# A diagonal LSTM on one core: background work in finer shares, and the packed form of a step up to 170 columns

**Trace summary.** The page is one execution under the profiler, slowest core; times in us unless marked ns, Lnnn a source line. Parts: engine busy times, 40 slices in busy tenths (PEclk is TensorE's granted clock), DMA queues, the critical chain, the costliest instruction groups (busy, mean ns, idle before and its releaser), DMA issues.

```text
span 1198.1 us, 22839 instructions
## 1 busy us (share of the span) xinstructions
PE 1049.5 (88%) x9380; PEld 728.3 (61%) x9380; DVE 987.9 (82%) x2375; ACT 644.5 (54%) x1266; POOL 13.4 (1%) x13
## 2 busy tenths in 40 slices
PE   1003778899999999999999999999999999999886
PEld 0003767888776665555444444555566678898886
DVE  8797888888888888878787778787877888888886
ACT  2001456666665656555554555555566666666654
POOL 3000000000000000000000000000000000000000
PEclk9555999999999999999999999999999999999998
DMA  9982121222212221211111111112111112111110
GB/s 368 408 315 99 54 77 59 67 75 85 90 54 75 87 88 61 100 66 66 66 66 67 66 64 64 60 60 91 57 65 73 56 49 76 67 58 50 53 43 29
DMA packets 28472, 107.14 MB, mean 89 GB/s; under 512 B 4048, under 2 KB 6736, under 8 KB 27344
## 3 DMA queue, kind: packets, MB, share of 16 engines
q1 hardware_dynamic: 28368, 105.69, 24.3%
HBM read 70.06 MB, written 35.62 MB: 88 GB/s over the span
## 4 chain that ended last, share of the span: by engine, by line
PE 59%; DVE 29%; issue 6%; ACT 4%; DMA 1%; SPq 0%; POOLq 0%; POOL 0%; DVEq 0%
PE gate L596 26%; PE gate L582 19%; PE gate L602 7%; PE gate L600 7%; DVE fio L383 4%; DVE x_norm L350 4%; ACT cell_g L487 4%; DVE cell_g L385 4%; DVE h_hi L398 3%; DVE h_lo L405 3%; DVE stats L283 3%; DVE h_out L403 2%; DVE x_lo L357 2%; DVE x_raw L423 2%; DMA bias_in<-in_b_ss 1%
## 5 line engine op out<-in xcount | busy, mean ns | idle before, releaser
L596 PE MATMUL gate<-h_hi,w_t 128*128 128x24 f16 (+31 forms) x4032 | 556.0, 275 | 45.3 <-DVE h_hi L398 25.6
L478 ACT ACTIVATE fio<-gate,bias,down 128x160 f32<-128x160 f32 (+29 forms) x576 | 333.9, 613 | 209.0 <-PE gate L602 207.8
L596 PEld LDWEIGHTS gate<-h_hi,w_t 128*128 128x128 f16 x4032 | 321.0, 98 | 194.7 <-DVE h_hi L398 34.7
L582 PE MATMUL gate<-x_hi,w_t 128*128 128x16 f16 (+32 forms) x2032 | 353.4, 274 | 0.0
L582 PE MATMUL gate<-x_lo,w_t 128*128 128x16 f16 (+32 forms) x1016 | 265.4, 274 | 0.0
L600 PE MATMUL gate<-h_lo,w_t 128*128 128x24 f16 (+31 forms) x1008 | 247.9, 275 | 0.0
L602 PE MATMUL gate<-h_lo,w_t 128*128 128x24 f16 (+31 forms) x1008 | 247.5, 275 | 0.0
L383 DVE TENSOR_TENSOR fio<-fio,cell_g 128x32 f32<-128x32 f32 (+32 forms) x254 | 175.7, 692 | 58.7 <-ACT cell_g L478 53.3
L582 PEld LDWEIGHTS gate<-x_hi,w_t 128*128 128x128 f16 x2032 | 177.6, 98 | 66.9
L487 ACT ACTIVATE cell_g<-cell_g 128x16 f32<-128x16 f32 (+32 forms) x254 | 106.3, 418 | 202.5 <-DVE cell_g L385 201.3
L398 DVE TENSOR_TENSOR h_hi<-fio,cell_g 128x16 f16<-128x16 f32 (+32 forms) x254 | 108.9, 429 | 118.8 <-ACT cell_g L487 118.8
(11 more groups left out here) (57 smaller groups left out, 278.8 us busy)
## 6 DMA issues: line engine op xcount, KB each, us to landing
stage<-in_x SPq DMA_DIRECT2D x64, 512.0 KB, 9.4
x_raw<-in_x_diag SPq DMA_DIRECT2D x4, 1024.0 KB, 4.8
out_diag<-x_raw SPq DMA_DIRECT2D x4, 1024.0 KB, 3.9
x_raw<-in_x_diag SPq DMA_DIRECT2D x4, 960.0 KB, 4.8
out_diag<-x_raw SPq DMA_DIRECT2D x4, 960.0 KB, 4.1
x_raw<-in_x_diag SPq DMA_DIRECT2D x4, 896.0 KB, 4.5
out_diag<-x_raw SPq DMA_DIRECT2D x4, 896.0 KB, 4.2
x_raw<-in_x_diag SPq DMA_DIRECT2D x4, 832.0 KB, 4.4
```

The lines of the kernel that those rows point to most:

```text
L478: last = nc.scalar.activation(out, banks[c][g][:, 0:n], func, bias=bias[:, g:g + 1], scale=down[:, 0:1])
L582: last = nc.tensor.matmul(out[g][:, 0:m], w_t[:, l, g, IS, :], moving, start=not small(t) and number == 0, stop=t == 0 and number == 2, sk ...
L596: nc.tensor.matmul(out[g], w_t[:, l, g, part, :], h_hi[:, c, a + shift:a + shift + n], start=False, stop=False, skip_group_check=True)
```

**Timings so far.**

| | before |
|---|---|
| median of 3 runs | 1200.25 us (1199.95 to 1200.72) |
| the profiled execution, its own time | 1199.98 us |
| its span, first to last instruction | 1198.1 us |
| matmuls busy | 1049.5 us, 88% |
| VectorE busy | 987.9 us, 82% |
| ScalarE busy | 644.5 us, 54% |
| mean granted TensorE clock | 0.957 |

**Computes.**

```python
i_s = jnp.einsum('oi,bihw->bohw', w_is, skew(x)) + b_is
def step(carry, ist):
    h, c = carry
    h_shift = jnp.pad(h, ((0, 0), (0, 0), (1, 0)))[:, :, :-1]
    gates = ist + w_ss[:, :, 0] @ h_shift + w_ss[:, :, 1] @ h + b_ss   # as einsums
    o, f, ig = sigmoid(gates[:, :3 * C]) in thirds
    g = tanh(gates[:, 3 * C:])
    c_new = f * c + ig * g
    h_new = o * tanh(c_new)
    return (h_new, c_new), h_new
x = x + unskew(scan(step) over the 127 diagonals of i_s)     # the conv is given _gn(x)
```

**Change tried.**

- `shares`: a wide block's background work is done in three shares (3, 3 and 2 images) in place of two, a narrow block's in two (4 and 4) in place of one.
- `normalise` becomes `normalise_first` and `normalise_rest`. The first stands between `cell_update` and `hidden`, that is, ahead of VectorE's wait for the tanh of the cell: one image of a wide share, or the subtraction of a narrow one. The rest stands where `normalise` stood.
- `SLOT` = 170: diagonals 15 to 20 and 106 to 110 go over to the packed form, 22 units in all. `one_add` asks that the first and the last diagonal of a block be packed; with it blocks 4 and 27 add x once instead of four times.
- A fourth staging buffer, which lies in chain 1's first two x buffers; chain 1's first loads go to another buffer or wait until it has been read (`x_buffer`). The first statistics instruction of the second eight images goes into unit (0,0) ahead of `hidden`.
- `STORED_EARLY`, `CLOSE`, `WAIT` and `SCALAR_STATS` are settings at values that leave the order of the units and the place of the statistics as they were; the code for them is cut here.

```diff
-STAGES = 3
+STAGES = 4
-SLOT = 128
+SLOT = 170
...
 def shares(k):
-    return 1 if k == 0 or BLOCKS[k][3] <= NARROW else 2
+    if k == 0:
+        return 1
+    return 2 if narrow(k) else 3
...
-    each = B // shares(k + 1)
-    return i, i * each, each
+    bounds = [-(-B * part // shares(k + 1)) for part in range(shares(k + 1) + 1)]
+    return i, bounds[i], bounds[i + 1] - bounds[i]
+
+def one_add(k):
+    t0, n, _, _ = BLOCKS[k]
+    return small(t0) and small(t0 + n - 1)
 def adds_to(k):
-    return sum(1 if small(t0 + n - 1) else n for t0, n, _, _ in BLOCKS[:k + 1])
+    return sum(1 if one_add(j) else BLOCKS[j][1] for j in range(k + 1))
...
+            whole = stage[:, j] if j < STAGES - 1 else x_raw[:, 1, 0:2].rearrange("p k n -> p (k n)")
...
+        def x_buffer(c, k):
+            return (k + 2 * c) % XBUF
...
             def load(c, k):
-                j = k % XBUF
+                j = x_buffer(c, k)
+                if c == 1 and j < 2 and k < XBUF:
+                    sp.wait_ge(s_stage_read[STAGES - 1], CHUNKS * (NB // STAGES))
...
+            def normalise_first(c, k, part, first, count):
+                dve.wait_ge(s_x[c][x_buffer(c, k)], 16 * (k // XBUF + 1))
+                if narrow(k):
+                    src, dst = images_of(c, k, first, count)
+                    nc.vector.tensor_tensor(dst, src, each(c, k, mean, first, count), ALU.subtract).then_inc(
+                        s_centred[c], 1)
+                    centred[c] += 1
+                else:
+                    normalise_image(c, k, first)
+
+            def normalise_rest(c, k, part, first, count):
+                if narrow(k):
+                    _, dst = images_of(c, k, first, count)
+                    dve.wait_ge(s_centred[c], centred[c])
+                    nc.vector.tensor_tensor(dst, dst, each(c, k, rstd, first, count), ALU.mult).then_inc(s_norm[c], 1)
+                    return
+                for b in range(first + 1, first + count):
+                    last = normalise_image(c, k, b)
+                last.then_inc(s_norm[c], 1)
...
                 cell_update(u, c, t)
+                for n in chunks[:1]:
+                    chunk_stats(n)
+                if share:
+                    normalise_first(c, k + 1, *share)
                 hidden(u, c, t)
                 add_x(c, t)
                 if u > 0:
-                    before, (k, i) = UNITS[u - 1][0], place(UNITS[u - 1][1])
-                    if share_at(k, i):
-                        split_low(before, k + 1, *share_at(k, i))
-                k, i = place(t)
-                if share_at(k, i):
-                    normalise(c, k + 1, *share_at(k, i)[1:])
-                if u < LEAD:
-                    for m in range(B + u * B // LEAD, B + (u + 1) * B // LEAD):
-                        image_stats(m)
+                    before, (kb, ib) = UNITS[u - 1][0], place(UNITS[u - 1][1])
+                    if share_at(kb, ib):
+                        split_low(before, kb + 1, *share_at(kb, ib))
+                if share:
+                    normalise_rest(c, k + 1, *share)
+                for n in chunks[1:]:
+                    chunk_stats(n)
```

More of the change, by code:

```diff
@@ L83, in plan_units @@
 def plan_units():
[L85 to L88, removed]
+    units, t = [(0, t) for t in range(LEAD)], 0
+    for t0 in range(LEAD, STEPS):
+        units.append((0, t0))
+        for _ in range(2 if t0 - t > CLOSE and t0 >= LEAD + WAIT else 1):
+            units.append((1, t))
+            t += 1
+    return units + [(1, t1) for t1 in range(t, STEPS)]
 UNITS = plan_units()
@@ L95, with narrow @@
     LARGE.append(LARGE[-1] + (not small(_t)))
+VECTOR_STATS = [m for m in range(NB) if m not in SCALAR_STATS]
+def narrow(k):
+    return BLOCKS[k][3] <= NARROW
 def shares(k):
-    return 1 if k == 0 or BLOCKS[k][3] <= NARROW else 2
+    if k == 0:
+        return 1
+    return 2 if narrow(k) else 3
 def shares_to(k):
@@ L263, in _ @@
                 for j in range(XBUF):
[L264 removed]
+                    sp.wait_ge(s_store[c][j], 16 * sum(x_buffer(c, k) == j for k in range(NBLK)))
         @block.vector
@@ L345, in normalise @@
                     dve.wait_ge(s_centred[c], centred[c])
-                    nc.vector.tensor_tensor(dst, dst, each(rstd), ALU.mult).then_inc(s_norm[c], 1)
+                    nc.vector.tensor_tensor(dst, dst, each(c, k, rstd, first, count), ALU.mult).then_inc(s_norm[c], 1)
                     return
-                for b in range(first, first + count):
-                    m = c * B + b
-                    last = nc.vector.tensor_scalar(dst[:, :, :, b], src[:, :, :, b], mean[:, m:m + 1],
-                                                   rstd[:, m:m + 1], ALU.subtract, ALU.mult)
+                for b in range(first + 1, first + count):
+                    last = normalise_image(c, k, b)
@@ L413, in add_x @@
                 t0, n, _, _ = BLOCKS[k]
-                here = x_raw[:, c, k % XBUF]
-                if not small(t0 + n - 1):
+                here = x_raw[:, c, x_buffer(c, k)]
+                if not one_add(k):
                     m = pixels(t)
@@ L440, in _ @@
                     start(1)
+                chunks = range(early + late * u // LEAD, early + late * (u + 1) // LEAD) if u < LEAD else range(0)
+                k, i = place(t)
+                share = share_at(k, i)
                 cell_update(u, c, t)
+                for n in chunks[:1]:
+                    chunk_stats(n)
+                if share:
+                    normalise_first(c, k + 1, *share)
                 hidden(u, c, t)
@@ L497, in _ @@
                            banks[0][3][:].bitcast(F16)[:, 0:G * C]).then_inc(s_wready, 1)
+            early = 2 * PIECES * sum(m < B for m in SCALAR_STATS)
+            late = 2 * PIECES * len(SCALAR_STATS) - early
+            for n in range(early):
+                stats_piece(n)
             split_high(0, 0, 0, 0, B)
@@ L510, in _ @@
                 tanh_cell(u, c, t)
+                if u < LEAD:
+                    for n in range(early + late * u // LEAD, early + late * (u + 1) // LEAD):
+                        stats_piece(n)
         @block.gpsimd
```

119 lines of the change are left out of this document (85 added, 34 removed).

**Predicted.** It took TensorE to bound the middle and VectorE plus one hole a unit the small blocks. Gains of 11.0 rising, 1.0 in block 8, 7.2 falling and 0.6 sum to 19.8 us: 1200.25 to 1180.4, own range 1177 to 1184.

**Outcome.** The edit saved 1.6% of the run time.

| | before | after |
| --- | --- | --- |
| median, us | 1200.32 (4 runs beside it) | 1181.51 (4 runs, 1181.33 to 1181.83) |
| ratio | 1 | 0.9843 [0.9826, 0.9861] |
| profiled execution, us | 1199.98 | 1181.44 |
| its span, us | 1198.1 | 1179.6 |

The account below looks back on a forecast made before the run.

Parts of the forecast that it names:

- What bounds the kernel: TensorE bounds the middle, blocks 9 to 23, which gain nothing; VectorE's instructions plus one hole a unit bound the small blocks.
- TensorE has headroom: Rival, 3%: blocks 8 to 23 save 1.9 to 2.3 us each as well, some 31 more, giving 1149 us.
- One image in the hole: Wide blocks: one image's normalisation per share fits VectorE's wait ahead of h_hi, freeing its full time, 0.275 us at 96 elements.
- the hole can't be used: Rival, 4%: tanh lengthens or the instruction ahead of h_hi costs its time anyway; 1202 us, no change.
- Thirds in place of halves: Wide blocks: three images in holes for an extra low part of 0.07 us; gains 1.42 to 1.78 us in blocks 3 to 7.
- Narrow blocks: Each half's subtraction goes into a hole: blocks 0 to 2 gain 2.7 us, blocks 27 to 30 have 1.16, 0.90, 0.64, 0.36.
- Blocks 8 to 11: Where TensorE takes over: only the matmuls' idle time in block 8 can go, 1.0 us; nothing from block 9.
- The packed form: Diagonals 15 to 20 and 106 to 110: worth 0.4 us, in the lightest units only; costs four more matmuls a unit.
- one addition a block: Blocks 4 and 27 add x once in place of four times: 0.14 us a chain, 0.3 a block.
- late: Rival, 12%: packed reads start VectorE late, so blocks 4, 5, 26 and 27 give nothing; 6.2 us less, 1186.6.
- light units gain more: Rival, 5%: two reads fewer shorten the product, sum, tanh, gate-read ring by 0.3 us; 4 us more, 1176.
- The last third too late: Rival, 6%: TensorE waits for the last share's low part, 1.3 us at 30 starts in blocks 9 to 23; 1219.

Follow-up runs that it names:

- the one at 1169.54: Changed kernel with wide shares of 4, 2, 2 images, low part moved into empty holes, and falling-side narrow blocks in one share again: 1169.54 us.
- the second experiment: Changed kernel with normalise_first put back directly ahead of normalise_rest, behind the addition; all else as changed: 1207.52 us, ratio 1.0061.
- even shares: Changed kernel with wide shares of 4, 2 and 2 images in place of 3, 3 and 2, nothing else: 1178.85 us, ratio 0.9821.
- the seventh experiment: Changed kernel with old shares and SLOT = 128, leaving only the placement ahead of h_hi and the staging: 1183.40 us, ratio 0.9862.
- the third experiment: Changed kernel with SLOT = 128 again, undoing the packed form and the single addition of blocks 4 and 27: 1181.79 us, ratio 0.9847.

**Where the prediction held, and where its terms missed.**

*What bounds the kernel* held. Blocks 12 to 22 agree with the kernel before to 0.01 us each, and none of the faster kernels moved them, the one at 1169.54 included. The rival by which TensorE has headroom there is out. That nothing would move from block 9 on was too simple: blocks 8 to 11 shift against each other while TensorE takes over. The Trainium skill ("Perfetto Trace Analysis", Identifying the Most-Contended Engine) has one read two measures for TensorE, the work done against the peak (MFU) and the busy share of weight loads. The prediction took only the second, 74% in block 9 before and after, where TensorE is never idle. The first would have agreed with the spacing of matmul starts: in block 13, 288 matmuls of 436 columns on average are 52.4 us at 2.4 GHz, by my estimate, of the 53.07 us that the block lasts.

*One image in the hole* held, with its size where the shares are even: blocks 5, 6 and 7 then gain 1.74, 1.79 and 1.81 for 1.60, 1.69 and 1.78. The idle time ahead of h_hi fell by 57 us over the program, also where TensorE is the bound and it is worth nothing; the second experiment priced the placement at 26.0 us, and it alone turns the change from slower to faster. The rival "the hole can't be used" is refuted by both.

*Thirds in place of halves* is the step that failed in its size: "the extra one costs 0.07". I took the price of 384 elements in rows of four and scaled it by elements; rows of three are shown with 4.5 ns each instead of 3.1. For both chains of block 7 the term was 2 x 0.07 = 0.14 us. The low parts went from 2.68 to 3.36 us, so it measured 0.68; with even shares it is 0.10. That is why my gains grew from 1.60 to 1.78 over blocks 5 to 7 while the measured ones, in the windows of the earlier trace rows, shrank from 1.40 to 1.32. The even shares give back 2.7 us. On ScalarE "costs nothing" held as far as can be seen, although its copy of 768 elements grew from 826 to 1342 ns: with the even shares the copies shrink too, and the two can't be told apart in that run.

*Narrow blocks* held on both sides, once the windows keep their shares together: 2.66 for my 2.7 in blocks 0 to 2, and 3.43 in blocks 27 to 30, where I had 3.1. With `SLOT` = 128, where no addition moves, blocks 27 and 28 to 30 gain 1.18 and 1.89 for 1.2 and 1.9. What I never priced is the whole share with its subtraction in the hole. It gains more than halves on the falling side (2.77 in blocks 28 to 30 of the seventh experiment, 1.89 in the third, which differ in the shares alone), and less on the rising side (2.39 against 2.67 in blocks 0 to 2). The holes are one reason: blocks 1 and 28 both prepare 384 elements, and their eight units have 2.2 us and 2.9 us of holes, 0.28 and 0.36 us each. A subtraction of 384 elements, 0.55 us long, needs 0.37. That is an argument from these traces; no run changed the hole alone.

*Blocks 8 to 11* gained 1.75 in place of 1.0. *Blocks 24 to 26* gained 3.10 in place of 4.1, and 3.79 with even shares, so 0.7 of that is the rows of three; in block 24 TensorE has no idle time left (29.49 of 29.49). *Block 27* is almost all TensorE's, as forecast (19.61 of 19.79 us busy).

*The packed form* and *one addition a block* stand in the sum with 0.4 and 0.6, and the third experiment takes out both: 0.3 in the medians, 0.75 by blocks. By blocks 0.58 of it lies in blocks 4, 5 and 27 to 30, where the additions are, and 0.17 in block 3; the two were not taken out one at a time. The rivals "late" and "light units gain more" are both refuted by that run.

*The start* was to give 0.2 and gave none (110.03 us to chain 1's first product, 109.99 before). In the kernels here it lies between 109.39 and 110.16 with how the first loads land, so 0.2 can't be seen in it.

*The last third too late* isn't there with three shares, and with four it is, where I said that it would act. Its price was another matter: I had 1.3 us a start from what stands ahead on VectorE, and it was 4.4 us of waiting and some 2.2 of lower clock (94 us at 42 starts). I had left out that the clock falls with such a stop: at 711.78, after 5.24 us without a matmul, it was at the lower level.

The misses cancel in part, and that is luck. By the last row of the table, too high: blocks 4 to 7 by 1.1 (5.80 for 6.87), 24 to 26 by 1.0, start and light units by 0.6 that no block shows as such; together 2.7. Too low: block 3 by 0.5, 8 to 11 by 0.75, 27 to 30 by 0.3; together 1.6. The difference is the 1.1 us by which 1180.4 was too fast.

**What to carry to other kernels.**

Look for the place where a saturated in-order engine still waits for another one on every turn, and put independent work of just that length there; here the same instructions were worth 26 us by their place alone. Cut such work by what lies contiguous, since a share's cost goes by its rows as well as its elements, and price a finer cut from an instruction of the same form. Then ask of the last piece whether it still comes before the engine that reads it: one share more cost 294 us.

**What had not been expected of the hardware.**

Half-precision output in rows of one or three elements, or of two or four from an odd start, took 367 to 376 ns for 47 or 48 rows, on VectorE, against 261 for 48 rows of two from an even start; with full-precision output 144 elements took 308. ScalarE's copy had the same step (405 against 312). After a stop of 5.24 us TensorE's matmuls of 480 columns started 0.40 us apart, with a granted clock of 0.50 from 711.78 to 714.46 us, and 0.20 apart at 714.92. The same lower level over block 0, where VectorE sets the pace, left that block at 8.16 us against 8.15.
